# GNN layer, first-layer bias of the edge columns: from a TensorE matmul to a ScalarE write into PSUM

## The diff under test

In the first layer's columns TensorE no longer opens a column with the bias matmul. ScalarE, after the two relus that empty a pair's PSUM halves, copies the bias (once loaded into all 128 partitions of SBUF) into both halves, each behind a wait for the relu of its column, and signals `drained` then. The four f32 products accumulate on it with `start=False`. The first pair of block 0 still has the bias matmul; the second layer is unchanged.

```diff
-def column_steps(nc, v, b, s, wl, wr, layer, one_bank):
+def column_steps(nc, v, b, s, wl, wr, layer, one_bank, bias=None):
...
         pe.wait_ge(s["drained"], CB * i + j + 1 + (one_bank and j % 2 == 0))
         z = b["ps_col"][buf]
-        te.matmul(z, v["ones3"][:], bias3[:, layer, 0, :], start=True, stop=False)
+        seeded = bias is not None and not (isinstance(i, int) and j < 2)
+        if not seeded:
+            te.matmul(z, v["ones3"][:], bias3[:, layer, 0, :], start=True, stop=False)
         for h in range(2 * H):
             last = te.matmul(z, b["colT"][buf][:, h, :], (wl if h < H else wr)[:, h % H, :],
-                             start=False, stop=(h == 2 * H - 1))
+                             start=False, stop=(h == 2 * H - 1), skip_group_check=seeded)
...
     col = column_steps(
-        nc, v, b, s, W["w1l_sb"], W["w1r_sb"], 0, one_bank=True)
+        nc, v, b, s, W["w1l_sb"], W["w1r_sb"], 0, one_bank=True, bias=True)
+    bias1, bias1_in, relu_made = sb("bias1", [P, D]), sem("bias1_in"), sem("col_relu_made")
...
+            act.dma_start(bias1[:], bass.AP(v["b1"].tensor, 0, [[0, P], [1, D]])).then_inc(bias1_in, 16)
...
                     se.activation(b["col_out"][:, q, :], b["ps_col"][n], ACT.Relu,
-                                  scale=b["col_rn"][:, n:n + 1]).then_inc(s["drained"], 1)
+                                  scale=b["col_rn"][:, n:n + 1]).then_inc(relu_made, 1)
+                for n in range(columns):
+                    act.wait_ge(relu_made, CB * i + j + n + 1)
+                    se.copy(b["ps_col"][n], bias1[:]).then_inc(s["drained"], 1)
...
+            act.wait_ge(bias1_in, 16)
             squares_1(0, 0)
```

## The program it belongs to

```python
def sage_conv(x, src, dst, Wl, bl, Wr, n):
    agg = segment_sum(x[src], dst, n)
    mean = agg / max(segment_sum(1, dst, n), 1)[:, None]
    out = mean @ Wl.T + bl + x @ Wr.T
    return out / max(norm(out, axis=-1, keepdims=True), 1e-12)

h = relu(sage_conv(x, src, dst, W1l, b1l, W1r, n))
h = sage_conv(h, src, dst, W2l, b2l, W2r, n)
out = layernorm(x + h)
```

## Where the time went without the edit

| | |
|---|---|
| time, median of 3 runs | 2852.09 us (2850.66 to 2855.64) |
| the profiled execution: its own time, its span | 2853.69 us, 2851.9 us |
| PE busy (TensorE matmul) | 2704.7 us (95%) |
| DVE busy (VectorE) | 2474.1 us (87%) |
| ACT busy (ScalarE) | 2175.2 us (76%) |
| POOL busy (GpSimd) | 1611.1 us (56%) |
| granted TensorE clock, mean | 0.991 of full speed |
| bias matmul of columns (L289), both layers | x450, first at 518.0 us |
| PE busy from 1200 to 2100 us | 895.37 of 900 us |

### Profiler output for the unedited kernel

The page is one execution under the profiler, slowest core; times in us unless marked ns, Lnnn a source line. Parts: engine busy times, 40 slices in busy tenths (PEclk is TensorE's granted clock), DMA queues, the critical chain, the costliest instruction groups (busy, mean ns, idle before and its releaser), DMA issues. The chain is left out here.

```text
span 2851.9 us, 65820 instructions
## 1 busy us (share of the span) xinstructions
PE 2704.7 (95%) x13987; PEld 2294.4 (80%) x14157; DVE 2474.1 (87%) x9474; ACT 2175.2 (76%) x8065; POOL 1611.1 (56%) x1695
## 2 busy tenths in 40 slices
PE   7999999999999999999999999999999699989897
PEld 6777777888888888888888888888888577777775
DVE  6989999888888888888888888999998799999997
ACT  6667777787787787878778778888888477777776
POOL 1011003777777777777777764544450477777776
PEclk9999999999999999999999999999999899999999
DMA  6677767777777777777777767777777456666664
GB/s 206 236 250 244 243 211 242 237 249 245 238 248 245 239 244 244 244 247 244 247 242 244 244 230 246 256 258 254 255 258 244 145 163 188 193 191 194 192 194 127
DMA packets 311245, 650.23 MB, mean 228 GB/s; under 512 B 64490, under 2 KB 181322, under 8 KB 311190
## 3 DMA queue, kind: packets, MB, share of 16 engines
q1 hardware_dynamic: 210336, 499.67, 51.3%
q0 software_dynamic: 67072, 119.14, 15.1%
q10 hardware_dynamic: 33782, 30.82, 3.2%
HBM read 355.23 MB, written 300.98 MB: 230 GB/s over the span
## 5 line engine op out<-in xcount | busy, mean ns | idle before, releaser
L698 PE MATMUL ps_z1b<-w1s_sb,xT_tile 128*128 128x256 f32 x1560 | 370.2, 380 | 10.6 <-DVEq L1071 4.5
L698 PE MATMUL ps_z2b<-w2s_sb,hT 128*128 128x256 f32 x1560 | 370.7, 381 | 6.6 <-ACT hT L820 5.3
L698 PE MATMUL ps_z1a<-w1s_sb,xT_tile 128*128 128x256 f32 x1568 | 371.8, 380 | 3.5 <-DMA xT_tile<-xT 1.7
L698 PE MATMUL ps_z2a<-w2s_sb,hT 128*128 128x256 f32 x1568 | 370.7, 379 | 2.2 <-ACT hT L820 1.4
L636 POOL DMA_INDIRECT got<-edge_records,e_idx x232 | 222.0, 957 | 208.8 <-DVE e_idx L1008 138.7
L698 PEld LDWEIGHTS ps_z2b<-w2s_sb,hT 128*128 128x128 f32 x1560 | 297.5, 191 | 46.7 <-ACT hT L820 4.4
L698 PEld LDWEIGHTS ps_z2a<-w2s_sb,hT 128*128 128x128 f32 x1568 | 298.0, 190 | 43.3 <-ACT hT L820 2.8
L698 PEld LDWEIGHTS ps_z1a<-w1s_sb,xT_tile 128*128 128x128 f32 x1568 | 299.0, 191 | 38.1
L698 PEld LDWEIGHTS ps_z1b<-w1s_sb,xT_tile 128*128 128x128 f32 x1560 | 297.5, 191 | 38.0
L1277 POOL DMA_INDIRECT gathered<-h_all,get_idx x224 | 224.8, 1003 | 154.0 <-DVE get_idx L1450 84.9
L1066 DVE BATCH_NORM_STATS2 stats<-o_tile 128x6 f32<-128x256 f32 x782 | 294.4, 418 | 13.5
(11 more groups left out here) (180 smaller groups left out, 6888.8 us busy)
## 6 DMA issues: line engine op xcount, KB each, us to landing
xT_tile<-xT SPq DMA_DIRECT2D x195, 512.0 KB, 4.9
x_tile<-x SPq DMA_DIRECT2D x195, 512.0 KB
h_all<-h_tile SPq DMA_DIRECT2D x195, 512.0 KB, 5.9
out<-o_tile SPq DMA_DIRECT2D x195, 512.0 KB
self_x<-own ACTq DMA_DIRECT2D x225, 128.0 KB
h_all<-col_out SPq DMA_DIRECT2D x225, 128.0 KB
own<-h_all SPq DMA_DIRECT2D x225, 128.0 KB
x_own<-self_x SPq DMA_DIRECT2D x225, 128.0 KB
```

The costliest lines, as they stand in the source:

```text
L698: last = te.matmul(z[:, r, :], aT[:, r, h, :], w[:, h, :], start=False, stop=(r == 1 and h == H - 1), skip_group_check=seeded)
```

## A guess before measuring

The prediction took TensorE, nearly always at work in the sweep and fed by ScalarE without slack, as the bound. Added waits of 62 us less 24 us for removed matmuls made 38 us slower: 2888 us, range 2842 to 2916.

## On the chip

Change in run time: +1.6%.

The changed kernel takes 2897.89 us (median of 4 runs, 2896.82 to 2899.65) against 2853.65 us beside it: ratio 1.0157, 95% interval [1.0139, 1.0174], so 44 us slower. The profiled execution took 2899.65 us, its span is 2897.9 us.

The account below looks back on a forecast made before the run.

Parts of the forecast that it names:

- ScalarE sits on the path with no slack: In the sweep, ScalarE hands TensorE its inputs with almost no time to spare, so most added delay becomes a TensorE wait.
- Two copies as 0.7 us of further delay: On ScalarE behind each pair's relus, two bias copies add 0.7 us of delay, about 2.8 us a block.
- 0.55 us a pair, 2.2 us a block: The part of the copies' delay that becomes TensorE waiting in the sweep, 62 us over 28 blocks.
- Some of it absorbed by VectorE coming earlier: Where relus waited 0.75 us for VectorE's norm, a longer period lets VectorE come earlier and absorb some delay.
- 24 us back from TensorE: Removing 223 bias matmuls in the sweep returns 0.11 us each to TensorE, 24 us, 0.9 us a block.
- The way to the other side: Engines shift within a block, ScalarE's spare time takes the copies, TensorE keeps 24 us: 2828 us; chance of faster 0.14.

## Looking back

### Why the prediction was right, and where its terms were off

The main cause: behind each two relus ScalarE comes 0.61 us later to its means and to its copy of the transposed inputs (colT), and in three of four such steps TensorE comes free just as these are ready, so that it stands idle. TensorE was idle 7 us of 1180 before and 62 us of 1220 in the changed kernel, which took 44 us more (2897.89 against 2853.65). In its trace the 0.61 us are the time of the two copies. But the waits in front of the copies, each for the end of a relu, are a second cause that overlaps the first: with the waits alone, no bias copies and the matmuls kept, the kernel took 2898.84 us against 2851.50, 47 us more.

**ScalarE sits on the path with no slack: right.** The prediction read that the transposes started just as the first mean was done, and that the products of a step with a colT copy started late already. In the changed kernel TensorE waits 16.8 us for means and 30.8 us for colT in 1000 us, against 0.7 us in all before. It forecast 2888 us; 2897.89 us were measured, inside its 2842 to 2916.

**Two copies as 0.7 us of further delay: nearly right, but the waits were left out.** The copies take 0.71 us a pair, 402 ns each on average, and start 0.30 us apart. The first starts 0.71 us after the relus, as the next instruction did before, and the first mean comes 1.51 us after them instead of 0.90. The delay of 0.61 us is thus the copies' own time. For the duration, the Trainium skill ("ScalarE: Activation LUTs", section What ACT_TABLE_LOAD costs) gives 186 ns + 0.833 ns an element for an ACTIVATE with immediate scale and bias, which makes 399 ns for 256 elements, an estimate. The trace agrees, here for a COPY, with its 402 ns.

What the prediction put at nothing is the waits that the copies bring. With them and no copies the next instruction started 1.03 us after the relus; the sequencer, which had issued a store 0.11 us ahead of the relus, issued it 1.61 us after their start, and ScalarE stood idle 0.45 us ahead of its next squares (sums of squares for the dense norm); over 45 such steps it was 0.34 us as the median. With the copies added to those waits, and the matmuls still there, the kernel took 62 us more than before, against 47 with the waits alone. So the copies add some 14 us to the waits; what they would cost without them was not measured.

**0.55 us a pair, 2.2 us a block: the size about right, the spread wrong.** The trace shows 1.34 us a block for colT and 0.37 us twice for a mean, 2.1 us. With the 0.17 us by which a matmul outlasts the next one's start, laid bare at each of the three stalls, it is 2.6 us, or 73 us over 28 blocks, an estimate; less the 24 us of the matmuls that leaves 49, against 44 measured. It is not spread evenly. With ScalarE writing the bias only in the relu steps ahead of the means (k = 0 and 3 of the six steps of a block) the kernel lost 38 us, only in k = 2, ahead of a colT copy, it lost 16 us, only in k = 5, ahead of the other colT copy, it lost nothing (ratio 0.9991). And the 38 us include a wait of 0.73 us a block in k = 2, where that run writes no bias.

**Some of it absorbed by VectorE coming earlier: wrong.** The relus of k = 2 waited 0.77 us on average for VectorE's norm (17.6 us in 23 waits); now they wait 0.87 us (20.0 in 23). VectorE waits for ScalarE in turn: its wait for the root of the dense norm rose from 10.8 to 46.9 us in 1000 us. That it got no lead because it is late through the same engine fits these waits; no run tests it. What was absorbed was absorbed in k = 5, whose colT copy had time to spare.

**24 us back from TensorE: the mis-sized term.** Without any bias in these columns the kernel gained 14 us (2837.71 against 2851.50). TensorE, earlier by 0.9 us a block, ran into ScalarE's colT copy and waited 0.42 us a block there, 12 us in all. In the changed kernel their absence earns 15 to 18 us, the difference to the run that copies and multiplies too (62 against 44). There TensorE waits 41.4 us in 1000 us, against 47.6 without the matmuls: a part of what it saves turns into waiting. The prediction counted 62 - 24 = 38 us; in the runs the side of ScalarE is 62 us and that of the matmuls 15 to 18.

**The way to the other side, the engines shifting until ScalarE's spare time takes the copies in:** it happened in one of the four relu steps of a block (k = 5), and not in the other three.

What stays open: how the loss divides between copies and waits in the changed kernel, where they overlap, and how the 47 us of the waits alone divide. 0.32 us in each of the three relu steps without slack would be 3 x 28 x 0.32 = 27 us, an estimate. With the two store issues moved ahead of the relus the wait cost 35 us instead of 47, while the same move cost the kernel before 7 us and made the changed kernel 14 us slower. So that the issues left behind by the stopped sequencer are a part of the loss is shown for the kernel without copies alone. A run with the copies and without the waits is missing.

### What to carry to other kernels

A write that an engine does behind its own earlier instruction brings two costs: its own time (here 0.60 us for two copies) and a wait for that instruction's end. The wait takes away the sequencer's lead, and where no work covers it, it opens a gap (0.32 us here) and brings DMA issues further down into the engine's way. Since the two overlap, taking out one need not win anything: without the copies the loss was still 47 us. Before moving work from a full engine to one with spare busy time, look in each kind of step at when the full engine comes free and when its input is ready; 20% idle is of use only where that idle time lies. Price what the full engine gets back by leaving the work out altogether: here 14 us where counting instructions said 24.

### What the runs showed of the hardware

- Where ScalarE's sequencer waits for its own relus and signals, with no work in between, the next instruction starts 1.03 us after the start of two relus instead of 0.71 us. Where the waits stand ahead of two copies, the first copy starts after 0.71 us.
- The waits stop the sequencer in both cases. Its next recorded instruction came 0.03 us after the second relu's end in the kernel with waits alone and 0.04 us after it in the changed kernel, in all 89 pairs from 700 to 1700 us.
- ScalarE's sequencer issued DMAs up to 1.8 us ahead of the engine's place in the program (the issue at 978.77, the squares behind it at 980.57). With the waits and no copies it issued them at 998.74 and 999.25, and two such issues, 0.34 us each and 0.51 us apart, were enough to leave the engine idle for 0.45 us.
- A 128x256 f32 copy by ScalarE from SBUF into PSUM took 402 ns on average, two in a row 0.71 us, starting 0.30 us apart; the relu of the same shape out of PSUM with a scale per row took 483 ns, two in a row 0.85 us.
